# Reordered preparation, VectorE's group loop turned by a step, and rising ranks in a recommendation kernel

### What does this kernel compute?

```python
u_emb = user_W[user_id]; i_emb = item_W[item_id]
c_emb = cat_W[item_category]; d_emb = dur_W[item_dur_bkt]
hist = hist_W[history_seq]
tb = jnp.broadcast_to(i_emb[:, None, :], hist.shape)
feat = jnp.concatenate([hist, tb, hist * tb, hist - tb], axis=-1)
h = relu(feat @ aW0 + ab0); h = relu(h @ aW1 + ab1)
scores = (h @ aW2 + ab2)[..., 0]
scores = jnp.where(history_seq == 0, -1e9, scores)
w = softmax(scores, axis=-1)
pooled = jnp.einsum('bl,bld->bd', w, hist)
x = concatenate([u_emb, i_emb, c_emb, d_emb, user_dense, item_dense, pooled], axis=-1)
h = relu(x @ mW0 + mb0); h = relu(h @ mW1 + mb1)
return sigmoid((h @ mW2 + mb2)[..., 0])
```

### Which lines change?

- The ids and group 0's history come in one load (`first`) in place of two; the attention weights are loaded ahead of the plan constants and the side features.
- GpSimd no longer fills `vals_all` and `rows_all`; VectorE fills the parts needed, in `masks` and in the last group.
- In VectorE's preparation the first sort step comes ahead of the counts; the extraction of group 0's rows, its first product, pooling and `finish` are moved into the preparation, ahead of the ranking's end. ScalarE's `split` comes after `copy_hist(0)`, and its first `copy_rows` waits no longer for the end of VectorE's preparation. ScalarE makes two of the table's parts.
- In the group loop `sum_before` and `finish` of the next group stand at the end of an iteration, not at the start of the next.
- Ranks rise: the groups 1 to 15 come with the smallest first.
- The part of dense layer 0 that needs only ids is issued ahead of the part with pooled rows; in a group's last chunk, `softmax` comes ahead of `extract` and `turn_item` after the scores.

The diff, cut to its core:

```diff
@@ SyncE
-            sp.dma_start(ids_nat[:, :, :], a["ids"]).then_inc(ids_loaded, 16)
-            sp.dma_start(hist_nat[:, 0, :], grouped(a["history"])[:, 0, :]).then_inc(hist_loaded[0], 16)
+            sp.dma_start(first[:, :], a["first"]).then_inc(first_loaded, 16)
...
@@ GpSimd
-            pool.memset(rows_x[:, :, :, :], 1.0)
-            pool.memset(vals_all[:, :], LAST_KEY)
-            pool.memset(rows_all[:, :], BASE + LAST).then_inc(pool_zeroed, 1)
+            pool.memset(rows_x[:, :, :, :], 1.0).then_inc(pool_zeroed, 1)
@@ ScalarE
-            rank_signs(1)
-            split(1)
-            rank_signs(2)
-            rank_signs(3)
-            split(2)
-            split(3)
...
-            act.wait_ge(pool_zeroed, 1)
-            act.wait_ge(zeroed, 1)
-            act.wait_ge(parts_ready, 1)
+            rank_signs(1)
+            rank_signs(2)
+            rank_signs(3)
...
             act.wait_ge(landed, 1)
             copy_hist(0)
+            split(1)
+            split(2)
+            split(3)
+            act.wait_ge(weights_loaded, 16)
+            act.wait_ge(pool_zeroed, 1)
             act.wait_ge(ui_ready, 1)
             copy_rows(0, 0)
...
@@ TensorE, after the last group
+            pe.wait_ge(pick_ready, G + 1)
+            layer0_ids()
             turn_late(G)
-            layer0(G)
+            layer0_late(G)
@@ VectorE, preparation
-            prepare(0, moved[:, 0:L], 0.0, 0)
-            dve.wait_ge(pool_zeroed, 1)
-            count_last(0, 0)
-            dve.wait_ge(prep_step, 10)
-            dve.sem_inc(prep_step, PREP - 10)
+            prepare(0, z_0[:, :], 0.0, 0)
+            dve.tensor_scalar(key_row[:, :], key[:, 0:L], LAST_KEY, None, ALU.is_le).then_inc(prep_step, 1)
+            chain(dve.tensor_scalar(has[:, :], key[:, L:W], LAST_KEY, None, ALU.is_gt))
             sort_step(0, idx[0][:, :])
...
+            sort_step(2, idx[2][:, :])
+            dve.wait_ge(landed, 1)
+            with dve.Fori(0, 1) as z:
+                extract(z, 0)
...
+                dve.wait_ge(item_kept, z + 1)
+                times_item(z, z, first=True)
+            dve.sem_inc(scores_read, 1)
+            dve.sem_inc(pooled, 1)
+            dve.wait_ge(pool_zeroed, 1)
+            sum_before(0, 0, 1)
+            finish(0, sum_of(0), 0)
+            dve.wait_ge(mlp_loaded, 16)
+            rest_of_tab(1)
+            rest_of_tab(2)
...
-            chain(dve.scalar_tensor_tensor(out=rank[:, :], in0=rank0[:, :], scalar=G1 * P / 2.0, in1=tie_n[:, :],
-                                           op0=ALU.add, op1=ALU.add))
+            chain(dve.tensor_tensor(rank_down[:, :], rank0[:, :], tie_n[:, :], ALU.add))
+            chain(dve.tensor_scalar(rank[:, :], rank_down[:, :], -1.0, G1 * P / 2.0 - 1.0, ALU.mult, ALU.add))
@@ VectorE, group loop
-                start = dve.compute_val(dve.snap(before % 2))
-                sum_before(before, start, dve.compute_val(dve.snap((before + 1) % 2)))
-                acc = finish(g, start, before)
+                acc = sum_of(dve.compute_val(dve.snap(before % 2)))
                 masks(g, before, next_before)
...
+                softmax(t5, last_chunk)
                 dve.wait_ge(landed, t5 + 2)
                 extract(g + 1, dve.compute_val(dve.snap((t5 + 1) % DEPTH)))
-                softmax(t5, last_chunk)
...
                 with dve.If(chunks < next_chunks):
                     with dve.Fori(chunks, next_chunks) as c:
                         sort_step(next_before + c)
+                next_half = dve.compute_val(dve.snap(next_before % 2))
+                sum_before(next_before, next_half, dve.compute_val(dve.snap((next_before + 1) % 2)))
+                finish(g + 1, sum_of(next_half), next_before)
@@ plan constants
-    limit = P * (np.arange(G) - 1.0) - G1 * P / 2
+    limit = G1 * P / 2 - P * (np.arange(G) * 1.0)
```

More of the change, by code:

```diff
@@ L102, in sem @@
             return ctx.enter_context(nc.semaphore(name))
-        ids_nat = sb("ids_nat", [P, 4, G], I32)
+        first = sb("first", [P, 4 * G + L], I32)
+        ids_nat = first[:, 0:4 * G].rearrange("p (k g) -> p k g", k=4)
+        hist_0 = first[:, 4 * G:4 * G + L]
         hist_nat = sb("hist_nat", [P, G, L], I32)
@@ L258, in build @@
         e9 = psS[:, 32:32 + SLOTS + 1]
-        iota_ps = psM0[:, 2 * P:3 * P]
-        ids_loaded = sem("ids_loaded")
-        hist_loaded = [sem(f"hist_loaded{k}") for k in range(4)]
+        count_ps = psM0[:, 2 * P:3 * P]
+        first_loaded = sem("first_loaded")
+        hist_loaded = [None] + [sem(f"hist_loaded{k}") for k in range(1, 4)]
         consts_loaded = sem("consts_loaded")
@@ L285, in build @@
         bias_read = sem("bias_read")
-        parts_ready = sem("parts_ready")
+        tab_step = sem("tab_step")
+        tab_rested = sem("tab_rested")
         pick_ready = sem("pick_ready")
@@ L414, in _ @@
                     refill(p, p)
+            sp.wait_ge(slots_ready, 2)
+            total = load_total(sp)
+            rounds = sp.snap((total + (DEPTH - 1)) // DEPTH)
             with sp.Fori(1, rounds) as i:
@@ L468, in _ @@
             act.wait_ge(consts_loaded, 16)
-            for k in range(4):
+            act.wait_ge(first_loaded, 16)
+            act.activation(sign_in[:, 0, :], hist_0, ACT.Sign, bias=c_below, scale=-1.0).then_inc(signs_ready, 1)
+            for k in range(1, 4):
                 act.wait_ge(hist_loaded[k], 16)
@@ L533, in _, with weigh @@
             copy_hist(0)
+            split(1)
[3 more added lines that the diff above has]
+            act.wait_ge(pool_zeroed, 1)
             act.wait_ge(ui_ready, 1)
             copy_rows(0, 0)
+            act.wait_ge(bias_done, 1)
+            act.activation(count_ps, iota, ACT.Copy)
+            act.activation(bias_last[:, :], psM0[0:D, 0:1], ACT.Identity, bias=b0[0:D, :]).then_inc(bias_read, 1)
+            act.wait_ge(transposed, 1)
+            act.activation(hT[:, :], psT[:, :], ACT.Copy).then_inc(hT_ready, 1)
             with act.Fori(0, 1) as z:
                 keep_item(z)
-            act.wait_ge(transposed, 1)
-            act.activation(hT[:, :], psT[:, :], ACT.Copy).then_inc(hT_ready, 1)
+            act.wait_ge(mlp_loaded, 16)
+            act.activation(tab_parts[:, :, 0:CD], tab, ACT.Copy).then_inc(tab_step, 1)
+            for k in range(1, 3):
+                act.wait_ge(tab_rested, k)
+                act.activation(tab_parts[:, :, k * CD:(k + 1) * CD], tab_rest[:, k - 1, :, :], ACT.Copy
+                               ).then_inc(tab_step, 1)
+            def weigh(t):
+                act.wait_ge(masked, t + 1)
+                act.activation(e9, score9[:, :], ACT.Exp, bias=neg_max[:, :]).then_inc(weighted, 1)
             def chunk(g, t, kind, last=False):
@@ L569, in chunk @@
                     act.activation(ids_pe[:, :], side_of(g + 1, S_CAT, S_CAT + 2), ACT.Copy).then_inc(ids_ready, 1)
-                act.wait_ge(pooled, t + 2)
                 if last:
[L573 to L577, removed]
+                    weigh(t)
+                    keep_item(g + 1)
+                    copy_rows(at, other)
+                else:
+                    act.wait_ge(pooled, t + 2)
+                    copy_rows(at, other)
+                    weigh(t)
                 if kind == 0:
@@ L692, in turn_late, with layer0_ids, layer0_late @@
                 pe.transpose(psX[0:XB, P:2 * P], x_late[:, :], ident).then_inc(late_done, 1)
-            def layer0(slot):
+            def layer0_ids():
+                for h in range(2):
+                    cols = slice(h * P, (h + 1) * P)
+                    pe.matmul(psM0[:, cols], mw0[:, 0, cols], xT[:, 0:P], start=(h == 0), stop=False,
+                              skip_group_check=True)
+                    pe.matmul(psM0[:, cols], mw_cd[:, cols], cd_T[:, :], start=False, stop=False, skip_group_check=True)
+            def layer0_late(slot):
                 pe.wait_ge(late_ready, slot + 1)
@@ L761, in chunk @@
                     early(g)
-                if last:
-                    turn_item(g + 1)
-                else:
+                if not last:
                     add_item(g)
@@ L938, in _ @@
[L938 to L957, removed]
@@ L958, in _ @@
-            dve.sem_inc(slots_ready, 1)
-            dve.wait_ge(plan_ready, 1)
-            with dve.Fori(0, 1) as z:
-                n_first = load_chunks(dve, z)
-                with dve.Fori(4, n_first) as c:
-                    sort_step(c)
-            dve.wait_ge(weights_loaded, 16)
-            dve.tensor_tensor(w_hist, w_hist, w_diff, ALU.add)
-            dve.tensor_scalar(w_item[D:P, :], w_item[D:P, :], -1.0, None, ALU.mult)
-            chain(dve.tensor_tensor(w_tmp[:, :], w_item[0:D, 0:D], w_diff_lo, ALU.subtract))
@@ L999, in _ @@
-            dve.wait_ge(bias_read, 1)
-            pick_group()
-            dve.wait_ge(mlp_loaded, 16)
-            rest = tab
-            for k in range(3):
```

(98 more changed lines are left out.)

107 lines of the change are left out of this document (33 added, 74 removed).

### Where does the old version spend its time?

One profiled execution on the slowest core, in us unless ns is written; L12 is line 12 of the kernel. 1 busy time (PEld: TensorE's weight loads), 2 busy tenths in 40 slices (PEclk: granted clock), 3 DMA queues, 4 the chain that ended last, 5 costly groups with the idle time before them and its releaser, 6 DMA issues.

```text
span 1068.5 us, 16997 instructions
## 1 busy us (share of the span) xinstructions
PE 764.1 (72%) x3417; PEld 430.8 (40%) x3418; DVE 676.2 (63%) x2055; ACT 404.7 (38%) x910; POOL 770.0 (72%) x812
## 2 busy tenths in 40 slices
PE   2337886677766887786887877766676668786876
PEld 1114353343433444434453443434353434443443
DVE  8577767357565575656657665666657576666654
ACT  5213543333334343343433433333333333343434
POOL 6727777777777777777777777777777777777760
PEclk9999988788888878788787977899888887888797
DMA  4102611211111111111111111111111111111110
GB/s 140 26 10 26 28 27 26 26 28 26 26 28 26 27 27 26 27 27 26 27 26 26 28 26 27 27 26 26 27 26 26 27 26 26 28 26 26 28 25 1
DMA packets 42759, 30.37 MB, mean 28 GB/s; under 512 B 28848, under 2 KB 28992, under 8 KB 42752
## 3 DMA queue, kind: packets, MB, share of 16 engines
q0 software_dynamic: 25728, 26.40, 15.2%
q1 hardware_dynamic: 17024, 3.90, 1.7%
HBM read 29.79 MB, written 0.01 MB: 28 GB/s over the span
## 4 chain that ended last, share of the span: by engine, by line
POOL 36%; issue 20%; POOLq 3%; PE 3%; DVE 1%; DMA 1%; ACT 1%; DVEq 0%; ACTq 0%; SPq 0%
POOL hist_in L436 36%; POOLq L453 2%; DMA hist_in<-in_table,idx 1%; PE psL L670 1%; PE psL L741 0%; PE psL L675 0%; PE psT L658 0%; POOLq L458 0%; POOLq L451 0%; PE psS L772 0%; DVE rows_x L1058 0%; PE psV L724 0%; PE psL L749 0%; DVE prod L1053 0%; DVE hot L1119 0%
## 5 line engine op out<-in xcount | busy, mean ns | idle before, releaser
L436 POOL DMA_INDIRECT hist_in<-in_table,idx x804 | 762.8, 949 | 268.4 <-issue 241.1
L658 PE MATMUL psT<-cst,hist_pe 128*128 128x128 f32 x432 | 84.4, 327 | 133.3 <-ACT hist_pe L519 133.3
L670 PE MATMUL psL<-itemT,aw 128*128 (+1 forms) x216 | 155.0, 809 | 1.5 <-ACT itemT L530 0.6
L1053 DVE TENSOR_TENSOR prod<-rows_x,psS 128x585 f32<-128x585 f32 x108 | 82.8, 766 | 103.9 <-issue 55.4
L675 PE MATMUL psL<-hT,aw 128*128 128x512 f32 x216 | 145.0, 759 | 0.0
L1044 DVE TENSOR_TENSOR pT<-psT,itemT 128x512 f32<-128x512 f32 x108 | 74.7, 692 | 111.1 <-ACT hT L561 95.2
L1058 DVE TENSOR_REDUCE rows_x<-prod 128x585 f32 x108 | 129.7, 1201 | 16.8 <-DVE prod L1053 12.2
L741 PE MATMUL psL<-pT,aw 128*128 128x512 f32 x214 | 126.7, 677 | 5.4 <-issue 2.3
L749 PE MATMUL psL<-h,aw 128*64 128x256 f32 x428 | 74.1, 426 | 75.8 <-ACT h L546 75.8
L658 PEld LDWEIGHTS psT<-cst,hist_pe 128*128 128x128 f32 x432 | 53.5, 160 | 178.0 <-ACT hist_pe L519 158.5
L546 ACT ACTIVATE h<-psL,aw 128x512 f32<-128x512 f32 x107 | 73.5, 687 | 123.2 <-PE psL L741 123.2
(11 more groups left out here) (201 smaller groups left out, 1052.4 us busy)
## 6 DMA issues: line engine op xcount, KB each, us to landing
hist_in<-in_table,idx POOLq DMA_INDIRECT x804, 2.4
idx<-rows_all SPq DMA_DIRECT2D x108, 4.0 KB
hist_nat<-in_history SPq DMA_DIRECT2D x3, 500.0 KB, 6.4
mw<-in_mlp SPq DMA_DIRECT2D x1, 658.5 KB, 7.6
aw<-in_attention SPq DMA_DIRECT2D x1, 420.5 KB, 6.8
cst<-in_consts SPq DMA_DIRECT2D x1, 348.5 KB, 3.2
side_nat<-in_side SPq DMA_DIRECT2D x1, 272.0 KB, 6.8
hist_nat<-in_history SPq DMA_DIRECT2D x1, 100.0 KB, 2.3
```

Source lines behind the costliest of these rows:

```text
L436: pool.indirect_dma_start(out=hist_in[:, p, j, :], out_offset=None, in_=a["table"], in_offset=bass.IndirectOffsetOnAxis(ap=idx[p][:, j:j + ...
L658: ins = pe.transpose(psT[:, q * P:(q + 1) * P], hist_pe[:, q * P:(q + 1) * P], ident)
L670: pe.matmul(psL1[:, :].rearrange("p (q n) -> p q n", q=PAIRS), w_item, item, start=True, stop=False)
L1053: dve.tensor_tensor(prod[:, :, :], rows_x[:, bass.ds(other, 1), :, :].rearrange("p o j f -> p (o j) f"), e9.rearrange("p (j o) -> p j o", ...
```

### What were the times without the change?

| | us |
|---|---|
| median of three runs | 1071.58 |
| profiled execution, its own time | 1070.45 |
| its span | 1068.5 |
| GpSimd busy | 770.0 (72%) |
| TensorE busy | 764.1 (72%) |
| VectorE busy | 676.2 (63%) |
| ScalarE busy | 404.7 (38%) |
| TensorE's granted clock, mean | 0.856 |

### What was predicted before the run?

The prediction took GpSimd's issuing of 804 row gathers, 1.25 us apart, as the bound. It took 17 us ahead of the long stretch and 6 us behind it from 1071.6, giving 1048.6 us: forecast 1049, range 1040 to 1059.

### Did it help?

The edit saved 1.4% of the run time.

The kernel after took 1057.41 us (median of four runs, 1053.78 to 1057.73), the kernel before 1071.91 us (1070.83 to 1074.59). The ratio is 0.9862 with a 95% interval of 0.9844 to 0.9879: 14.5 us faster.

A forecast was written before the change was run, and what follows sets the result against it.

The forecast's parts named there:

- Main cause: Whole kernel: GpSimd's issuing of 804 gathers, 1.25 us apart, sets the time; the change acts only ahead of and behind them.
- The stall by the fills: Start of preparation: VectorE's id conversions took 5.34 us, ending with GpSimd's second fill; without fills, first gather at 8 us.
- Pick at 62 us and the restart at 66 us: End of VectorE's ranking: pick ends near 62 us, not 66.4, and GpSimd goes on near 66 us with the sixth block.
- 17 us gained: Ahead of the long gather stretch: the sixth block begins near 66 us in place of 82.97, 17 us off the time.
- The tail: Behind the last gather, 29.5 us before: largest group last puts the last history copy 6.5 us after it; 6 us gained altogether.
- The early issue of the ids' part and the turned loop: Behind the last gather: the dense layer's early part saves 1 us, counted within the 6 us gained there.
- The rival: Each group's end: rising groups add a sort step; 3 us of GpSimd waiting in 15 groups gives 1094 us; chance of slower 0.03.

### Why was the forecast nearly right, and where its sum was off?

The forecast was 1049 us, within 1040 to 1059, and faster; 1057.41 us was measured. Direction and place were right, the size was too large: 14.5 us in place of 23.

The terms: a chunk is the rows of up to eight ids per sample. Its gathers are a block; they go into one of four buffers, which is free again once ScalarE has copied the chunk of four blocks earlier out of it. `pick`, the end of VectorE's ranking of the samples, is what the work on every chunk after the first waits for.

**Main cause, as forecast.** The time is set by GpSimd's 804 gathers, 1.25 us apart, and the change lets them run on sooner. Before, GpSimd stood 18.0 us, until 72.97 us, ahead of the fifth block of gathers, because ScalarE's first copies waited for the end of VectorE's preparation; from there 35 gathers bring it to the tenth block at 116.75 us. After, the tenth block begins at 107.79 us, and from there to the last gather both kernels need the same, 921.3 and 920.4 us. These 9.0 us are most of the gain. The tenth block starts at the later of two limits, the fifth block plus 43.7 us and the start of chunk 5's copy plus 1.4 us; all nine profiles fit this within 0.2 us. Holding the fifth block until pick alone left the tenth block at 107.5 us; putting GpSimd's two fills back alone brought it to 109.2 us; both together to 113.1 us, with 1063.5 us in place of 1055 to 1058. So the early refill and the missing fills carry 5.3 of the 9.0 us. The other 3.7 us fit the splits of the dense layer's table, which VectorE did before between pick and chunk 0's copies, from 66.36 to 69.74 us; no run put these back alone.

**The stall by the fills was right.** VectorE's four conversions of ids took 5.34 us and ended with GpSimd's second fill; without the fills 0.41 us; with the fills back, VectorE's first operation, now another one, took 4.80 us in place of 0.27, and pick ended 4.9 us later. The Trainium skill says in "SBUF — State Buffer", section "Who interferes with whom", that VectorE's two-port operations and GpSimd's lock one pair of ports for a whole instruction, and the one issued later waits. The trace agrees: the 4.80 us began inside the first fill and ended 0.12 us after the second. That this operation ran in a two-port mode no run shows by itself.

**Pick at 62 us and the restart at 66 us were right** (61.7 and 67.14 us measured, so 15.9 us gained at the sixth block of gathers where 17 were forecast).

**The step that failed: "17 us gained".** The gain at the sixth block was carried to the end as if GpSimd had only gathers to issue from there. Before, the copies ran ahead of it (chunk 5's began at 113.27 us, the tenth block at 116.75), and this slack was taken for granted though GpSimd was to come 16 us sooner. After, GpSimd waited 2.5, 2.1 and 3.3 us for copies, and 15.9 us became 9.0. One reason is the short ninth block of three gathers, there in both kernels, behind which the tenth comes soon. The other is TensorE's pace: from the copy of chunk 1 to that of chunk 5 passed 34.2 us before and 40.7 us after, 3.1 us more up to chunk 2's copy and 3.5 us more between those of chunks 3 and 5. The first part is the clock: chunk 1's matmuls and the permutation of the samples ran at a granted clock of 0.50 until 68 us and 0.74 to 75 us, having come after 12 us with 0.14 us of work (two pieces of one matmul took 2.08 us in place of 1.12); the kernel before, whose TensorE started from idleness just the same, did chunk 0's first products at that pace, and the permutation at full clock. The Trainium skill, "TensorE: Matmul & The Clock Gate", section "What's actually happening", calls the lower level the default, which activity lifts; the trace agrees, since extra matmuls in the idle stretch held the clock at 1.00 from 50 to 62 us. They didn't make the kernel measurably faster, though (1055.04 us, against 1055.24 and 1057.41 us in two comparisons of the kernel after).

**The tail was over-counted: 6 us forecast, 2.9 measured.** That the largest group should come last was right as a direction: with falling ranks again, the tail was 30.2 us, against 27.5 to 28.6 us in all profiles with rising ones. But the last copy of history rows came 10.3 us after the last gather's end and not 6.5. Two things had not been priced. ScalarE waited for rows: the last full block's last gather was issued at 1026.96 us and its rows were copied only at 1032.05, and landings took up to 4.9 us there, where 2.4 us is usual. And TensorE, now idle for 5.72 us ahead of that chunk, had a clock of 0.66 (mean of 1030 to 1040 us; 1.00 with falling ranks), so its matmuls took up to twice as long and the two last copies stood 7.38 us apart in place of 5.04. The early issue of the ids' part and the turned loop, 1 us in the forecast, gave 0.3 us by the profile with falling ranks.

**The rival was unfounded.** No wait of GpSimd above plain issue is found between 108 us and the last gather: the sort step that rising groups add at a group's end, forecast as the strongest way to a slower kernel (3 us of waiting in each of 15 groups), cost nothing there.

**What stays open.** The kernel after runs at either about 1055 or about 1057.5 us. In four profiles that are nearly alike up to there, TensorE's clock returned near 66 us or near 72 us, and the tenth block began at 105.1 and 105.6 us or at 107.7 and 107.8 us, which is of that size. But both profiles of the unchanged kernel are of the later return (1057.73 and 1057.87 us), so the link is argued and not shown. For the same reason it stays open how much the early refill and the missing fills bring each alone: in both runs with only one of them undone the clock returned early, and beside another early profile (105.6 us at the tenth block) they cost 1.9 and 3.6 us. Nor was it found why the granted clock had a mean of 0.58 from 94 to 104 us in that kernel, and 0.83 in the kernel before.

### What carries over to other kernels?

A gain at the point where the bounding engine restarts is not yet a gain at the end: follow it until a stretch that is the same in both kernels, and ask at each buffer on the way whether its release, too, comes sooner. Where the start of such a stretch is the later of two limits, a part undone alone can hide behind the other limit; undo them together before calling a part worthless. And compare only profiles in which the clock came back alike: here its return moved the tenth block by about 2 us, more than some of the edits. Look for GpSimd's fills beside VectorE's first work: here two of them held it for 4.5 us.

### What did the runs show of the hardware that was not expected?

Some rows landed slowly. These are the last lines of the view of the ring of gathered rows: in the kernel after from 300 to 350 us, then from 1000 us to the end, then, with falling ranks, 85 to 105 us, where group 0's last chunks are gathered, and the same stretch in the kernel after:

```profile
DMA to landing us min/median/max: 2.3/2.4/2.7
```

```profile
DMA to landing us min/median/max: 2.4/2.7/4.9
```

```profile
DMA to landing us min/median/max: 5.5/7.4/8.9
```

```profile
DMA to landing us min/median/max: 3.5/3.9/6.7
```

In the last chunks of a group most samples have no ids left and all these fetch the table's last row. That this makes them slow fits the place, but wasn't tested, and both profiles (13 and 15 gathers) fetch group 0's rows by the same ids and still differ by 3.5 us in the median.

Gathers were held up too, it seems by VectorE: the one that began at 50.32 us took 2.89 us in place of 0.94, beside a VectorE operation on two SBUF operands from 49.12 to 52.39 us. In all six profiles in which a gather met this operation it took 2.9 to 4.1 us and ended 0.8 us after it.

```profile
49.12 3.27 DVE L1078 TENSOR_TENSOR v<-wide_f,v 128x3000 bf16<-128x3000 f32 x1
50.32 2.89 POOL L439 DMA_INDIRECT hist_in<-in_table,idx  x1 [0.30 <-issue]
```
